# Dot layer of a graph network: TensorE's single jobs behind the products with weights instead of in front of them

## The chip, the cores and the metric

The kernel runs on one core of a Trainium2 chip, as one launch. The metric is the device time of the launch in microseconds; the time shown is the median of three runs. In what follows PE is TensorE (matmuls; PEld its weight loads), DVE is VectorE, ACT is ScalarE, POOL is GpSimd and SP is SyncE, whose queue starts the transfers. Every engine takes its own instructions in the order in which they are written; a semaphore wait holds whatever stands behind it on that engine.

## The reference

Four graph layers run one after the other over `x` (16 batches, 1024 nodes, 64 features) with one adjacency matrix of 1024 x 1024; each ends with a residual and a layer norm. Only the last one, the dot layer, is touched. Its core, cut:

```python
def _gat_layer(h, mask, b):
    scores = jnp.einsum('...nd,...md->...nm', h, h)
    scores = jnp.where(mask, scores, NEG)
    attn = jax.nn.softmax(scores, axis=-1)
    return jnp.einsum('...nm,...md->...nd', attn, h) + b
...
h = jnp.einsum('bnc,hdc->bhnd', x, Wh)               # 4 heads
out_h = _gat_layer(h, mask[None, None], bh[None, :, None, :])
cat = jnp.transpose(out_h, (0, 2, 1, 3)).reshape(B, N, H * D)
z = jax.nn.leaky_relu(cat, negative_slope=0.2)
h2 = jnp.einsum('bnk,dk->bnd', z, Wo)
out2 = _gat_layer(h2, mask[None], bo)                # second attention
z2 = jax.nn.leaky_relu(out2, negative_slope=0.2)
...                                                  # layer norm, gamma, beta
```

## The kernel before

The dot layer is written out by hand with semaphores, each engine's program on its own. A batch is 20 steps of attention. The four heads are two pairs; a pair takes eight steps, one per tile of 128 nodes: steps s0 to s7 for the first pair, r0 to r7 for the second. The second attention takes four steps, e0 to e3, of two node tiles each, and these stand at the end of the steps of the following batch (after its r7). So the order is s0 to s7, r0 to r7, e0 to e3, then s0 of the next batch. Batch 0 has no e steps, and the last batch's second attention is a tail behind the loop.

In a step four things happen to one tile, and each has two halves:

- PE writes the scores into two PSUM tiles (`scores_heads`, L1330 to L1336; `scores_second`, L1354 to L1363).
- ACT takes the exponential of each half (`weights`, L1183 or L1190).
- DVE multiplies each half by the adjacency mask (`mask_heads`, L1034; `mask_second`, L1041).
- PE multiplies the values by the masked weights into `ps_out` (`multiply`: L1378 in `multiply_heads`, L1392 in `multiply_second`).

The last is one step late: in step q, PE computes the scores of q and the products of q - 1 (`Before(st)`). The weights lie in a ring of four buffers.

Beside this there are single jobs, one of a kind per batch and pair, which all write the one PSUM tile `ps_prep` and hand over to ACT or DVE. `jobs(st)` holds PE's, by the step's name:

- `make_g` (L1274 to L1280) at s5 for the second pair and at e1 for the next batch's first pair (at r2 in batch 0). `g` is the heads' weight product applied to x. DVE multiplies it by x (`multiply_g`, L996, tile `products`) **ahead of the two masks of the same step**.
- `norm_g` (L1287) in the step after that (s6, e2): it adds the norms from `products`. ACT then rounds g (`round_g`, L1143), and DVE takes the rest (`lower_g`, L1001) a step later (s7, e3), again ahead of the masks.
- `make_heads` (L1295) at s0 and r5, followed by ACT's `slope_heads` (L1158) and, one step later, DVE's `leaky_heads` (L1013).
- `make_h` (L1305) at r0, `norm_h` (L1318) at r1, `turn_values` (L1313) at r2, `turn_x` (L1265) at r3.

DVE's order in a step, cut to the two lines that matter:

```python
if at == "s5":
    multiply_g(b, st.s, 1)
...
mask_heads(st, 0)
```

At s0 DVE also divides the second attention's sums (`divide_second`, L1047) between the two masks; it waits until the products of e3 are done. POOL does the layer norms of the batch before.

Of the kernel before, what the change touches and what calls it, by code (L numbers as in the profile page):

```python
# [29 lines left out]
def wait(engine, semaphore, count):  # L30

    if not isinstance(count, int) or count > 0:
        engine.wait_ge(semaphore, count)
# [647 lines left out]
def dot_layer(nc, stage, keep, ins, out):  # L681

    with ExitStack() as stack:
# [129 lines left out]
        with nc.Block() as block:  # L813
# [430 lines left out]
            def _(pe):  # L1244
# [25 lines left out]
                def make_g(b, s, pair):  # L1270

                    pe.wait_ge(x_low_ready, 2 * (b + 1))
                    for h in range(HALVES):
                        pe.matmul(ps_prep[:, cols(h)], form_high[rows(h), pair, :], x_high[s][rows(h), cols(h)],  # L1274
                                  start=True, stop=False)
                    for h in range(HALVES):
                        pe.matmul(ps_prep[:, cols(h)], form_low[rows(h), pair, :], x_high[s][rows(h), cols(h)],
                                  start=False, stop=False)
                    for h in range(HALVES):
                        last = pe.matmul(ps_prep[:, cols(h)], form_high[rows(h), pair, :], x_low[s][rows(h), cols(h)],  # L1280
                                         start=False, stop=True)
                    last.then_inc(g_full, 1)

                def norm_g(b, pair):
                    pe.wait_ge(products_ready, PAIRS * b + pair + 1)
                    for h in range(HALVES):
                        last = pe.matmul(ps_prep[:, cols(h)], minus_sum[:, :], products[:, cols(h)], start=False,  # L1287
                                         stop=True, skip_group_check=True)
                    last.then_inc(norm_full, 1)

                def make_heads(b, pair):
                    pe.wait_ge(mixture_ready, HALVES * (PAIRS * b + pair + 1))
                    for half in range(HALVES):
                        for g in range(2):
                            last = pe.matmul(ps_prep[rows(g ^ half), cols(half)], post[rows(g), pair, :],  # L1295
                                             mixture[pair][rows(g), cols(half)], start=True, stop=True,
                                             skip_group_check=True)
                    last.then_inc(heads_full, 1)
# [17 lines left out]
                def norm_h(n):  # L1316
                    pe.wait_ge(h_squares_ready, n + 1)
                    pe.matmul(ps_prep[:, cols(1)], minus_sum[:, :], h_squares[:, :], start=True, stop=True)\  # L1318
                      .then_inc(h_norm_full, 1)
# [47 lines left out]
                def multiply_heads(st):  # L1367
                    if st.t == 0 and st.phase == 0 and not st.first:
                        if st.has_ended:
                            pe.wait_ge(mixed_ready, st.b - 1)  # L1370
                        else:
                            pe.wait_ge(mixture_ready, HEADS * st.b)
                    if st.t == 0 and st.phase == 1:
                        pe.wait_ge(mixture_ready, HEADS * st.b + 2)
                    for half in range(HALVES):
                        pe.wait_ge(weights_ready, st.item + half + 1)
                        for g in range(2):
                            last = pe.matmul(ps_out[rows(g), cols(half)], x_stage[st.s][:, st.t, g, :],  # L1378
                                             weights[st.slot + half][:, cols(g)], start=(st.t == 0),
                                             stop=(st.t == TILES - 1), skip_group_check=True)  # L1380
                        last.then_inc(weights_used, 1)

                def multiply_second(q, slot, n, p, wait_out):
                    if p == 0:
                        pe.wait_ge(h_values_ready, n + 1)
                        wait_out()
                    for u in range(2):
                        t = 2 * p + u
                        pe.wait_ge(weights_ready, 2 * q + u + 1)
                        for i in range(TILES):  # L1390
                            for c in range(COLS):
                                last = pe.matmul(ps_out[c * SIDE:(c + 1) * SIDE, i * WIDE:i * WIDE + AUG],  # L1392
                                                 weights[slot + u][:, i * P + c * SIDE:i * P + (c + 1) * SIDE],
                                                 h_values[:, t, :], start=(t == 0 and i % PER_BANK == 0),
                                                 stop=(t == TILES - 1), skip_group_check=True)
                        last.then_inc(weights_used, 1)

                def multiply(st):
                    if st.phase == SECOND:
                        multiply_second(st.q, st.slot, st.b - 1, st.t,  # L1400
                                        lambda: pe.wait_ge(mixture_ready, HEADS * (st.b + 1)))
                    else:
                        multiply_heads(st)

                def jobs(st):
                    at, ended, b, s = st.name, st.has_ended, st.b, st.s
                    if at == ("s0" if ended else "s2") and not st.first:
                        pe.wait_ge(g_low_ready, PAIRS * b + 1)
                        pe.wait_ge(cat_ready, PAIRS * b - 1)
                        make_heads(b - 1, 1)  # L1410
                    if at == "s5":
                        pe.wait_ge(g_low_ready, PAIRS * b + 1)
                        wait(pe, cat_ready, PAIRS * b)
                        make_g(b, s, 1)
                    if at == "s6":
                        norm_g(b, 1)
                    if at == "r0" and not st.first:
                        pe.wait_ge(g_low_ready, PAIRS * b + 2)
                        make_h(b - 1)
                    if at == "r1" and not st.first:  # L1420
                        norm_h(b - 1)
                    if at == "r2" and not st.first:
                        turn_values(b - 1)
                    if at == ("r0" if st.first else "r3") and not st.last:
                        pe.wait_ge(g_low_ready, PAIRS * b + 2)
                        if not st.first:
                            pe.wait_ge(h_norm_ready, b)
                            pe.wait_ge(h_values_ready, b)
                        turn_x(b + 1, 1 - s)
                    if at == ("r2" if st.first else "e1") and not st.last:  # L1430
                        if not st.first:
                            pe.wait_ge(cat_ready, PAIRS * b + 1)
                        make_g(b + 1, 1 - s, 0)
                    if at == ("r3" if st.first else "e2") and not st.last:
                        norm_g(b + 1, 0)
                    if at == ("r6" if st.first else "r5"):
                        if st.first:
                            pe.wait_ge(g_low_ready, PAIRS + 1)
                        elif not st.last:
                            pe.wait_ge(x_low_ready, 2 * (b + 2))  # L1440
                        else:
                            pe.wait_ge(h_norm_ready, b)
                            pe.wait_ge(h_values_ready, b)
                        make_heads(b, 0)

                def run(st):
                    starts_all = st.starts and st.first
                    before = None if starts_all else Before(st)
                    if st.phase == SECOND:
                        scores_second(st.q, st.b - 1, st.t, before.phase != SECOND)  # L1450
                    else:
                        scores_heads(st, before is None or before.phase != SECOND)
                    jobs(st)
                    if before is not None:
                        multiply(before)

                turn_x(0, 0)
                make_g(0, 0, 0)
# [468 lines left out]
```

## Time and profile before

| what | value |
|---|---|
| median of 3 runs | 2091.6 us (2090.79 to 2094.11) |
| the profiled execution's own time | 2092.67 us |
| its span, first to last instruction | 2090.9 us |
| mean granted TensorE clock | 0.959 |
| PE, DVE, ACT, POOL busy, share of the span | 91%, 78%, 60%, 28% |

The dot layer takes up the stretch from about 760 us to the end. One batch of it, from one e1 to the next, takes 80.7 us, and the batches repeat to a few hundredths of a microsecond. The lines of the timeline show the start (us from the span's start), the duration, the engine, the line, and in brackets how long the engine had stood idle before and on whom it had waited. Where several instructions of one kind follow each other the timeline merges them (x2, x8) into one line.

### The profile page before, as it was taken

What the parts mean: (1) busy time and instruction counts of PE and PEld (TensorE: products, weight loads), DVE (VectorE), ACT (ScalarE), POOL (GpSimd) and SP (SyncE); (2) the same over time, 40 slices, a digit from 0 to 9 for tenths busy, and PEclk for the clock granted to TensorE, in tenths of its full rate; (3) what the DMA queues carried; (4) which work ended last, traced back from release to release, by engine and by line L of the source; (5) the groups of instructions that cost most, each with busy time, mean ns of one, the idle gap of its engine ahead of it and who ended that gap; (6) DMA issues with size and microseconds to landing.
All of it is one profiled execution on the core that took longest, in us unless ns stands there. A gap on an engine that the chain in (4) does not pass through costs nothing.

```text
span 2090.9 us, 51901 instructions
## 1 busy us (share of the span) xinstructions
PE 1913.1 (91%) x22356; PEld 1186.8 (57%) x22356; DVE 1626.3 (78%) x1913; ACT 1250.6 (60%) x2298; POOL 587.9 (28%) x453
## 2 busy tenths in 40 slices
PE   6999759995999659999999999999999999999983
PEld 4888637774888534455455455455455554554543
DVE  3999828874999657787887887888888888878863
ACT  3677756652777636655656656656656656656552
POOL 0233238872223300021221311212212212212214
PEclk8999969997999879999999999999999999999996
DMA  6000000000000000001101001000011010010010
GB/s 162 3 4 3 3 1 1 1 1 2 4 3 3 2 5 20 24 12 37 27 12 37 21 17 37 22 17 27 13 36 27 12 37 27 12 37 27 12 38 20
DMA packets 50348, 42.20 MB, mean 20 GB/s; under 512 B 33096, under 2 KB 36744, under 8 KB 50120
## 3 DMA queue, kind: packets, MB, share of 16 engines
q1 hardware_dynamic: 50120, 38.89, 6.8%
q8 instruction: 176, 2.88, 0.6%
q14 instruction: 52, 0.43, 0.1%
HBM read 25.76 MB, written 4.72 MB: 15 GB/s over the span
## 4 chain that ended last, share of the span: by engine, by line
PE 57%; DVE 5%; POOL 1%; issue 1%; ACT 0%; DMA 0%; SPq 0%; ACTq 0%; POOLq 0%; DVEq 0%
PE fourth_ps_out L1378 21%; PE fourth_ps_scores L1330 7%; PE fourth_ps_out L1392 6%; PE fourth_ps_scores L1333 5%; PE fourth_ps_scores L1336 5%; DVE fourth_weights L1034 3%; PE fourth_ps_scores L1354 2%; PE fourth_ps_prep L1295 2%; PE fourth_ps_prep L1305 2%; PE fourth_ps_scores L1363 1%; PE fourth_ps_scores L1357 1%; PE fourth_ps_scores L1360 1%; PE fourth_ps_prep L1287 1%; PE fourth_ps_prep L1265 1%; DVE fourth_cat L1013 1%
## 5 line engine op out<-in xcount | busy, mean ns | idle before, releaser
L1034 DVE TENSOR_TENSOR fourth_weights<-fourth_weights,keep_mask 128x1024 f32<-128x1024 f32 x512 | 666.5, 1342 | 109.2 <-ACT fourth_weights L1183 107.2
L1183 ACT ACTIVATE fourth_weights<-fourth_ps_scores 128x1024 f32<-128x1024 f32 x512 | 497.3, 1024 | 357.9 <-PE fourth_ps_scores L1336 337.2
L1378 PE MATMUL fourth_ps_out<-fourth_weights,fourth_x_stage 128*64 128x512 f32 x2048 | 498.0, 605 | 4.4 <-DVE fourth_weights L1034 4.4
L1378 PEld LDWEIGHTS fourth_ps_out<-fourth_weights,fourth_x_stage 128*64 128x64 f32 x2048 | 124.3, 136 | 250.4 <-issue 217.1
L1330 PE MATMUL fourth_ps_scores<-fourth_g_high,fourth_x_high 64*128 64x512 f32 x1024 | 230.1, 446 | 2.6 <-DVE fourth_g_low L1001 2.4
L1330 PEld LDWEIGHTS fourth_ps_scores<-fourth_g_high,fourth_x_high 64*128 64x128 f32 x1024 | 96.2, 184 | 201.3 <-issue 101.4
L1333 PE MATMUL fourth_ps_scores<-fourth_g_high,fourth_x_low 64*128 64x512 f32 x1024 | 202.7, 392 | 0.0
L1336 PE MATMUL fourth_ps_scores<-fourth_g_low,fourth_x_high 64*128 64x512 f32 x1024 | 201.6, 390 | 0.0
L1190 ACT ACTIVATE fourth_weights<-fourth_ps_scores 128x1024 f32<-128x1024 f32 x128 | 125.2, 1026 | 113.3 <-PE fourth_ps_scores L1363 113.3
L1041 DVE TENSOR_TENSOR fourth_weights<-fourth_weights,keep_mask 128x1024 f32<-128x1024 f32 x128 | 153.1, 1237 | 43.3 <-ACT fourth_weights L1190 43.3
L434 DVE SCALAR_TENSOR_TENSOR first_weights<-first_ps_row,first_gain,keep_mask 128x1024 f32<-128x1024 f32 x128 | 159.3, 1267 | 2.5 <-ACT first_ps_row L535 2.5
L434 DVE SCALAR_TENSOR_TENSOR third_weights<-third_ps_row,third_gain,keep_mask 128x1024 f32<-128x1024 f32 x128 | 159.3, 1267 | 2.5 <-ACT third_ps_row L535 2.5
L900 POOL TENSOR_TENSOR fourth_biased<-fourth_mixed,fourth_rows_in 128x512 f32<-128x512 f32 x16 | 33.3, 2084 | 439.4 <-DVE fourth_mixed L1049 439.4
L648 PE MATMUL first_ps_out<-first_values,first_weights 128*64 128x65 f32 x4096 | 139.8, 224 | 9.2 <-DVE first_weights L434 7.3
L648 PE MATMUL third_ps_out<-third_values,third_weights 128*64 128x65 f32 x4096 | 139.7, 224 | 9.2 <-DVE third_weights L434 7.3
L1392 PEld LDWEIGHTS fourth_ps_out<-fourth_h_values,fourth_weights 128*64 128x64 f32 x4096 | 124.6, 138 | 29.9 <-issue 28.9
L648 PEld LDWEIGHTS first_ps_out<-first_values,first_weights 128*64 128x64 f32 x4096 | 127.4, 138 | 20.1 <-DVE first_weights L434 13.9
L648 PEld LDWEIGHTS third_ps_out<-third_values,third_weights 128*64 128x64 f32 x4096 | 127.3, 138 | 20.1 <-DVE third_weights L434 14.1
L1392 PE MATMUL fourth_ps_out<-fourth_h_values,fourth_weights 128*64 128x65 f32 x4096 | 133.3, 223 | 0.9 <-DVE fourth_weights L1041 0.9
L1336 PEld LDWEIGHTS fourth_ps_scores<-fourth_g_low,fourth_x_high 64*128 64x128 f32 x1024 | 96.8, 185 | 23.0
L1333 PEld LDWEIGHTS fourth_ps_scores<-fourth_g_high,fourth_x_low 64*128 64x128 f32 x1024 | 96.8, 186 | 11.1
L996 DVE TENSOR_TENSOR fourth_products<-fourth_ps_prep,fourth_x_high 128x1024 fp32r<-128x1024 f32 x32 | 39.2, 1224 | 42.8 <-PE fourth_ps_prep L1280 42.8
(264 smaller groups left out, 3010.1 us busy)
## 6 DMA issues: line engine op xcount, KB each, us to landing
fourth_recip_wide<-recip_out SPq DMA_DIRECT2D x128, 128.0 KB, 3.0
setup_adj<-in_adj SPq DMA_DIRECT2D x8, 512.0 KB, 6.8
fourth_h_high<-fourth_h_high SPq DMA_DIRECT2D x32, 128.0 KB, 2.9
fourth_h_low<-fourth_h_low SPq DMA_DIRECT2D x32, 128.0 KB, 2.5
out<-keep_x SPq DMA_DIRECT2D x16, 256.0 KB, 2.6
dens_out<-fourth_mixture SPq DMA_DIRECT2D x64, 4.0 KB
keep_x<-in_x SPq DMA_DIRECT2D x1, 512.0 KB, 11.1
fourth_dens<-dens_out SPq DMA_DIRECT2D x32, 8.0 KB, 1.6
```

The lines of the kernel that those rows point to most:

```text
L434: dve.scalar_tensor_tensor(out=weights[t % RING][:, :], in0=ps_row[s][:, :], scalar=gain[s][:, t:t + 1], in1=keep.mask[:, t, :].bitcast(F3 ...
L648: last = pe.matmul(ps_out[part, i * WIDE:i * WIDE + AUG], weights[t % RING][:, i * P + c * SIDE:i * P + (c + 1) * SIDE], values[s][:, t, 0 ...
L1034: dve.tensor_tensor(buf, buf, keep.mask[:, st.t, cols(half)].bitcast(F32).unsqueeze(1) .to_broadcast([P, 2, HALF]), ALU.mult).then_inc(wei ...
L1041: dve.tensor_tensor(buf[:, :], buf[:, :], keep.mask[:, 2 * p + u, :].bitcast(F32), ALU.mult)\
L1183: act.activation(weights[st.slot + half][:, :], ps_scores[half][:, :], ACT.Exp)\
L1190: act.activation(weights[slot + u][:, :], ps_scores[u][:, :], ACT.Exp).then_inc(exp_ready, 2)
L1295: last = pe.matmul(ps_prep[rows(g ^ half), cols(half)], post[rows(g), pair, :], mixture[pair][rows(g), cols(half)], start=True, stop=True, ...
L1330: pe.matmul(ps_scores[half][:, cols(g)], x_high[s][rows(g), nodes], g_high[pair][rows(g), cols(half)], start=True, stop=False)
L1333: pe.matmul(ps_scores[half][:, cols(g)], x_low[s][rows(g), nodes], g_high[pair][rows(g), cols(half)], start=False, stop=False)
L1336: last = pe.matmul(ps_scores[half][:, cols(g)], x_high[s][rows(g), nodes], g_low[pair][rows(g), cols(half)], start=False, stop=True)
L1378: last = pe.matmul(ps_out[rows(g), cols(half)], x_stage[st.s][:, st.t, g, :], weights[st.slot + half][:, cols(g)], start=(st.t == 0), stop ...
L1392: last = pe.matmul(ps_out[c * SIDE:(c + 1) * SIDE, i * WIDE:i * WIDE + AUG], weights[slot + u][:, i * P + c * SIDE:i * P + (c + 1) * SIDE] ...
```

## The change

In `run` of PE's program two statements change places: the products of the step before now stand ahead of the jobs of this step. All other engines' programs stay as they were, word for word.

```diff
                         scores_heads(st, before is None or before.phase != SECOND)
-                    jobs(st)
                     if before is not None:
                         multiply(before)
+                    jobs(st)
```

In ten of the 20 steps of a batch `jobs` holds something. First place: PE at s5 and s6 of batch 3. `fourth_scores0/1` are the two score tiles, `fourth_weights0` to `3` the ring; the rows stand in program order, and the number at the end is how many of a kind follow each other. Before, the end of s5's scores, the job, the products of s4, and the first row of s6:

```order
L1336 MATMUL fourth_ps_scores1<-fourth_g_low0,fourth_x_high1 128x512 x2
L1274 MATMUL fourth_ps_prep<-fourth_x_high1,fourth_form_high 128x512 x2
L1277 MATMUL fourth_ps_prep<-fourth_x_high1,fourth_form_low 128x512 x2
L1280 MATMUL fourth_ps_prep<-fourth_x_low1,fourth_form_high 128x512 x2
L1378 MATMUL fourth_ps_out<-fourth_weights0,fourth_x_stage1 64x512 x2
L1378 MATMUL fourth_ps_out<-fourth_weights1,fourth_x_stage1 64x512 x2
L1330 MATMUL fourth_ps_scores0<-fourth_g_high0,fourth_x_high1 128x512 x2
```

The same place with the change:

```order
L1336 MATMUL fourth_ps_scores1<-fourth_g_low0,fourth_x_high1 128x512 x2
L1378 MATMUL fourth_ps_out<-fourth_weights0,fourth_x_stage1 64x512 x2
L1378 MATMUL fourth_ps_out<-fourth_weights1,fourth_x_stage1 64x512 x2
L1274 MATMUL fourth_ps_prep<-fourth_x_high1,fourth_form_high 128x512 x2
L1277 MATMUL fourth_ps_prep<-fourth_x_high1,fourth_form_low 128x512 x2
L1280 MATMUL fourth_ps_prep<-fourth_x_low1,fourth_form_high 128x512 x2
L1330 MATMUL fourth_ps_scores0<-fourth_g_high0,fourth_x_high1 128x512 x2
```

`make_g` has moved behind the four products of s4. One step on, at s6, the products of s5 (from `fourth_weights2` and `3`) and `norm_g`, before:

```order
L1336 MATMUL fourth_ps_scores1<-fourth_g_low0,fourth_x_high1 128x512 x2
L1287 MATMUL fourth_ps_prep<-fourth_products,fourth_minus_sum 128x512 x2
L1378 MATMUL fourth_ps_out<-fourth_weights2,fourth_x_stage1 64x512 x2
L1378 MATMUL fourth_ps_out<-fourth_weights3,fourth_x_stage1 64x512 x2
L1330 MATMUL fourth_ps_scores0<-fourth_g_high0,fourth_x_high1 128x512 x2
```

and with the change:

```order
L1336 MATMUL fourth_ps_scores1<-fourth_g_low0,fourth_x_high1 128x512 x2
L1378 MATMUL fourth_ps_out<-fourth_weights2,fourth_x_stage1 64x512 x2
L1378 MATMUL fourth_ps_out<-fourth_weights3,fourth_x_stage1 64x512 x2
L1287 MATMUL fourth_ps_prep<-fourth_products,fourth_minus_sum 128x512 x2
L1330 MATMUL fourth_ps_scores0<-fourth_g_high0,fourth_x_high1 128x512 x2
```

The products of s5 now follow s6's scores directly, and `norm_g` follows them. DVE's rows at the same place (end of s4, s5 and s6 of batch 3) are the same in both kernels:

```order
L105 TENSOR_SCALAR fourth_inner_minus_mean<-fourth_inner_sums 128x8
L996 TENSOR_TENSOR fourth_products<-fourth_ps_prep,fourth_x_high1 128x1024
L1034 TENSOR_TENSOR fourth_weights2<-fourth_weights2,keep_mask 128x1024
L1034 TENSOR_TENSOR fourth_weights3<-fourth_weights3,keep_mask 128x1024
L1034 TENSOR_TENSOR fourth_weights0<-fourth_weights0,keep_mask 128x1024
L1034 TENSOR_TENSOR fourth_weights1<-fourth_weights1,keep_mask 128x1024
```

L996 reads what `make_g` writes, and the masks of `fourth_weights2` and `3` (step s5) stand behind it.

## Rows read from the trace of the kernel before

**Rows 1.** Windows: from:to, length, busy (count) by engine, clock, DMA share, GB/s.

```profile
242.00:257.00 15.00, 10.01 (x299) 9.07 (x294) 11.83 (x17) 7.67 (x32) 5.32 (x5) 1.00 0.01 2
900.00:2000.00 1100.00, 1095.63 (x9370) 572.37 (x9370) 915.74 (x874) 673.30 (x779) 258.89 (x151) 1.00 0.09 24
2042.00:2045.80 3.80, 3.80 (x18) 3.20 (x20) 0.72 (x1) 1.09 (x2) 0.00 (x0) 0.50 0.00 0
```

**Rows 2.** Waits of the dot layer (880 us on): total us, times, longest.

```profile
DVE fourth_products L996 <- PE fourth_ps_prep L1280: 37.4, 28, 2.1
...
PE fourth_ps_out L1378 <- DVE fourth_weights L1034: 4.4, 13, 0.3
```

**Rows 3.** Timeline of PE, steps s4, s5 and start of s6.

```profile
1237.80 0.50 PE L1330 MATMUL fourth_ps_scores<-fourth_g_high,fourth_x_high 64*128 64x512 f32 x2
1238.14 0.40 PE L1333 MATMUL fourth_ps_scores<-fourth_g_high,fourth_x_low 64*128 64x512 f32 x2
...
1239.38 1.94 PE L1378 MATMUL fourth_ps_out<-fourth_weights,fourth_x_stage 128*64 128x512 f32 x8
1241.25 0.51 PE L1330 MATMUL fourth_ps_scores<-fourth_g_high,fourth_x_high 64*128 64x512 f32 x2
...
1242.76 0.39 PE L1274 MATMUL fourth_ps_prep<-fourth_x_high,fourth_form_high 64*128 64x512 f32 x2
...
1245.41 0.50 PE L1330 MATMUL fourth_ps_scores<-fourth_g_high,fourth_x_high 64*128 64x512 f32 x2
```

**Rows 4.** Timeline of DVE, step s5.

```profile
1243.66 1.22 DVE L996 TENSOR_TENSOR fourth_products<-fourth_ps_prep,fourth_x_high 128x1024 fp32r<-128x1024 f32 x1 [0.58 <-PE fourth_ps_prep L1280]
1244.80 2.35 DVE L1034 TENSOR_TENSOR fourth_weights<-fourth_weights,keep_mask 128x1024 f32<-128x1024 f32 x2
```

**Rows 5.** Timeline of PE, steps e1 to e3.

```profile
1208.66 0.50 PE L1354 MATMUL fourth_ps_scores<-fourth_h_high 64*128 64x512 f32 x2
...
1210.62 0.39 PE L1274 MATMUL fourth_ps_prep<-fourth_x_high,fourth_form_high 64*128 64x512 f32 x2
...
1213.43 0.50 PE L1354 MATMUL fourth_ps_scores<-fourth_h_high 64*128 64x512 f32 x2
...
1216.14 2.09 PE L1392 MATMUL fourth_ps_out<-fourth_h_values,fourth_weights 128*64 128x65 f32 x64
1218.16 0.50 PE L1354 MATMUL fourth_ps_scores<-fourth_h_high 64*128 64x512 f32 x2
...
1220.22 2.09 PE L1392 MATMUL fourth_ps_out<-fourth_h_values,fourth_weights 128*64 128x65 f32 x64
```

**Rows 6.** Timeline of DVE, step e1.

```profile
1211.52 1.22 DVE L996 TENSOR_TENSOR fourth_products<-fourth_ps_prep,fourth_x_high 128x1024 fp32r<-128x1024 f32 x1 [2.09 <-PE fourth_ps_prep L1280]
1212.66 2.35 DVE L1041 TENSOR_TENSOR fourth_weights<-fourth_weights,keep_mask 128x1024 f32<-128x1024 f32 x2
```

**Rows 7.** Timeline of all engines, steps s0 to s2.

```profile
1223.83 1.09 PE L1295 MATMUL fourth_ps_prep<-fourth_mixture,fourth_post 64*64 64x512 f32 x8
...
1224.36 1.23 DVE L1034 TENSOR_TENSOR fourth_weights<-fourth_weights,keep_mask 128x1024 f32<-128x1024 f32 x1 [1.48 <-ACT fourth_weights L1183]
...
1226.99 0.21 DVE L1047 RECIPROCAL fourth_recip<-fourth_ps_out 128x8 f32<-128x8 f32 x1 [1.40 <-PE fourth_ps_out L1392]
...
1228.97 1.22 DVE L1013 TENSOR_TENSOR fourth_cat<-fourth_ps_prep,fourth_sloped 128x1024 f32<-128x1024 f32 x1
...
1233.33 1.08 PE L1378 MATMUL fourth_ps_out<-fourth_weights,fourth_x_stage 128*64 128x512 f32 x4 [0.33 <-DVE fourth_weights L1034]
```

**Rows 8.** Timeline of ACT, steps s6 and s7.

```profile
1248.29 1.03 ACT L1143 ACTIVATE fourth_g_high<-fourth_ps_prep 128x1024 fp32r<-128x1024 f32 x1
1250.58 1.94 ACT L1183 ACTIVATE fourth_weights<-fourth_ps_scores 128x1024 f32<-128x1024 f32 x2 [1.25 <-PE fourth_ps_scores L1336]
```

**Rows 9.** Timeline of DVE, masks of step r0.

```profile
1255.09 4.27 DVE L1034 TENSOR_TENSOR fourth_weights<-fourth_weights,keep_mask 128x1024 f32<-128x1024 f32 x2 [0.17 <-ACT fourth_weights L1183]
```

**Rows 10.** Timeline of PE, first layer: a wait at full clock.

```profile
243.43 1.15 PE L635 MATMUL first_ps_out<-first_mean_row,keep_empty 128*64 128x65 f32 x32 [1.13 <-DVE first_mixed L444]
```

## The prediction

> **What bounds the kernel now.** I read the windows first. Over the 1,100 us from 900 to 2000, which is all dot layer, PE is busy for 1,095.63 us at a granted clock of 1.00, while DVE is busy for 915.74 us and ACT for 673.30 [rows 1]. A busy PE need not be at its peak, so next I read the timeline of PE for gaps and for the distance from one start to the next. A plain step, without a job, is as regular as clockwork: scores from 1237.80, products from 1239.38, next scores at 1241.25 [rows 3]. That is 1.58 us for the scores and 1.87 for the products, 3.45 a step. The waits say the same: PE waited for masked weights 13 times in the whole layer, for 4.4 us in all, and each of these is the 0.33 us at one place of the batch [rows 2, 7]. So PE's own work sets the time. The change takes none of it away, and the most that it can win is these 4.4 us. What it can lose is any new wait on PE, since PE has nothing to make it up with. The work to do is therefore to follow, job by job, who gets his input later.
>
> **What moves.** In a step with a job, the products of the step before start earlier by the job's length, and the job's result comes later by the products' length, 1.87 us in the s and r steps. In the e steps scores take 2.06 us (1218.16 to 1220.22) and products 2.02 (1216.14 to 1218.16) [rows 5]. No instruction is added or removed and no DMA moves. SP's queue follows ACT's and DVE's tiles, which it gets hundredths to some 2 us earlier or later, and nobody is near to waiting for it.
>
> **The two places where it costs.** `make_g` is the only job whose reader stands *ahead of the masks of the same step* on DVE. DVE is already waiting for it today: 28 waits of up to 2.1 us, 37.4 us in all [rows 2]. These waits cost nothing now, because PE asks for the masked weights a whole step later.
>
> *Step s5.* Today s5's scores start at 1241.25 and `make_g` at 1242.76 [rows 3]; `products` start at 1243.66, the masks at 1244.80, and both masks are done at 1244.80 + 2.35 = 1247.15, the first at 1244.80 + 1.22 = 1246.02 (one undisturbed mask takes 1.22 to 1.23) [rows 4, 7]. With the change `make_g` starts at 1241.25 + 1.58 + 1.87 = 1244.70, which is 1.94 later. The first pair of such matmuls behind products holds PE for 0.34 us (1237.80 to 1238.14), the others for 0.23 (the remaining 1.17 of 1.51 over five pairs) [rows 3]; behind products that falls on `make_g` instead of on the next scores, so 0.11 more, 2.05 later in all. So `products` start at 1245.71, the masks are done at 1248.07 and 1249.20. PE's total up to the scores of s6 is the same, they start at 1245.41 as now [rows 3], and as `norm_g` no longer stands ahead of them, the products of s5 are due at 1245.41 + 1.58 = 1246.99. Their weights are there at 1248.07 plus the 0.05 or so of a handover (taken from `products`: the last pair of `make_g` starts at 1242.76 + 2 x 0.23 and lasts 0.39, to 1243.61, and `products` start at 1243.66): a wait of 1.13. The first half of the products lasts 0.93, to 1249.05; the second mask is done at 1249.25 with its handover: 0.20 more. **1.33 us** a time. Put shortly: the weights have 1.6 us to spare at this place now, the job in front of them gave 0.7 of that, and the delay is 2.05.
>
> *Step e1.* `make_g` starts at 1210.62 today [rows 5] and at 1208.66 + 2.06 + 2.02 = 1212.74 with the change, 2.12 later, with the 0.11 2.23. The masks, from 1212.66 [rows 6], are then done at 1216.11 and 1217.24. The products of e1 are due at 1213.43 + 2.06 = 1215.49 and start at 1216.16: 0.67. Half of 2.02 later, at 1217.17, they want the second mask, which is there at 1217.29: 0.12. **0.79 us** a time.
>
> Queued behind the waiting products are `norm_g` and the next scores, behind them `round_g` on ACT and `lower_g` on DVE. At s6 `norm_g` then ends at about 1250.95, against a `round_g` at 1248.29 today [rows 8]; `round_g` is done at 1252.0, about when ACT could begin with the exponentials of s7, for which PE, 1.33 late, makes the scores some 1.3 us later than today's 1250.58 [rows 8]. `lower_g` ends near 1253.5, ahead of r0's scores at 1254.3, which need it. One step of slack swallows the rest; I find no third wait there.
>
> **The other jobs.** Their readers stand behind the exponentials (ACT) or a step later (DVE), so they have that step as cover. `make_heads` at r5 comes 1.87 later; ACT's `slope_heads` then ends just as the scores of r6 are ready, `leaky_heads` 0.2 later than now, and the masks of r6 keep over 0.4 us in hand. At r0 the products of s7 come ahead of `make_h`, so ACT copies the mixture 1.8 earlier and rounds h 0.4 earlier than now. `norm_h`, `turn_values` and `turn_x` leave 0.5 us or more everywhere. If such a cover were gone, each would cost its overrun once a batch.
>
> **What it gives back.** At s0 the products of e3 no longer stand behind `make_heads` (1.09 us [rows 7]), so DVE's `divide_second`, which waits for them (1.40 us idle at 1226.99 [rows 7]), starts 1.0 earlier, and so do `leaky_heads` and the masks of s1. `leaky_heads` now starts at 1228.97 [rows 7] and will be bound by `slope_heads` at 1228.0. The 0.33 us wait at 1233.33 [rows 7] goes: 0.33 x 14 batches, 4.6 us (4.4 recorded).
>
> **The sum.** s5 occurs in 16 batches, and batch 0 has the same order once more at r2: 17 x 1.33 = 22.6. e1 occurs in batches 1 to 14: 14 x 0.79 = 11.1. Less 4.6: +29.1 us. The profiled execution took 2092.67 us by its own time, 1.07 above the median of 2091.6, so I forecast 2121.8 for it and **2121 us** for the median.
>
> What the trace can't show is what a job costs with other neighbours: seven of the ten jobs a batch (all but `make_g` twice and `make_h`, which have the shapes of the scores and of the products) get products ahead and scores behind instead of the reverse. A change of neighbours shows as 0.11 us above; 7 x 16 x 0.11 = 12 us either way. I take nothing, as each order has one change from scores' shape and one back to it, and keep 2109 to 2133 for the range.
>
> **The rivals.**
>
> *It gets faster, 2086 to 2087.* If the products' head start is all that matters, only the 4.6 us go: 2087. It needs the first mask of s5 to be done by 1246.99, that is a delay of 0.97 or less, where I get 2.05; it would hold if `products` could start before all of `make_g` is done. Against it: DVE's 0.58 and 2.09 idle ahead of L996 end with the last matmul of `make_g` [rows 4, 6]. 4 in 100.
>
> *Only one of the places costs.* If the handover or the masks are a little quicker at e1, s5 alone costs: 2091.6 + 22.6 - 4.6 = 2110; and if s5's second half were free as well, 2106. 8 in 100.
>
> *POOL's work meets other masks.* Two masks take 2.35 us undisturbed but 4.27 at r0, beside POOL's layer norm [rows 4, 9]. With s5 and s6 late, this meeting moves to the masks of s7, whose second half has only 0.2 us in hand by my times. If it slips by 0.8 in the 14 batches with a layer norm: 11 more, 2132. 8 in 100.
>
> *The clock falls.* PE stands still 31 times. In the tail the clock was 0.50 for 3.80 us [rows 1], the lower of the two levels (1.2 of 2.4 GHz), which loses 1.9 us of work. If every wait led to such a stretch, 31 x 1.9 = 59 more: 2180. Against it: in the first layer PE stood still for 1.13 us at 242.3 [rows 10], and the clock stayed at 1.00 for the 15 us around, in which PE was busy for only 10 [rows 1]. 3 in 100. The Trainium skill, page "TensorE: Matmul & The Clock Gate", section "A second HAM failure mode: psum-queue depth-cycling", tells of a kernel whose short but frequent idles between groups of matmuls were enough to make the clock go up and down; by that rule the time would be this rival's 2180, while the trace as far as it goes (clock 1.00 over those 15 us with several waits) speaks for no fall.
>
> **How the numbers follow.** The main case, two waits a batch, has 77 in 100. A difference below 0.2% (about 4 us) can't be told from none here. The fast rival lies at the edge of that, so I split it: faster 0.02, same 0.03 with a little for a chain that hides both waits, slower 0.95. The range takes the neighbours' 12 us to both sides of 2121 and the one-place and POOL rivals: 2106 to 2134. It leaves out the clock and the fast case.
>
> **What would show it.** Right: the waits list PE L1378 behind DVE L1034 some 17 times at about 1.1 us (and again at 0.2), PE L1392 behind DVE L1041 14 times at about 0.7; DVE's idle ahead of L996 grows by 2 us each, to some 2.6 and 4.2; the 0.33 at s2 is gone; a batch takes 82.5 us instead of 80.7. Wrong: PE idle elsewhere (s7, r6), PE's busy time itself changed, the clock below 1.00 between 900 and 2000, or a DVE that doesn't wait longer.

## The result

The changed kernel takes 2122.46 us (median of 4 runs, 2121.86 to 2123.58) against 2092.12 for the kernel before in the same comparison: a ratio of 1.0145, 95% interval 1.0127 to 1.0162. The forecast was 2121, slower. The profiled execution spans 2120.1 us, 29.2 more than the 2090.9 of before.

The windows of the changed kernel, over 1,120 us of the dot layer (from:to, length, busy and count of PE, PEld, DVE, ACT and POOL, then the clock, DMA share, GB/s):

```profile
900.00:2020.00 1120.00, 1096.44 (x9396) 573.01 (x9396) 918.91 (x871) 677.38 (x776) 247.22 (x150) 1.00 0.09 24
```

The clock stays at 1.00, so nothing is lost there. PE is now idle for 23.6 us of this stretch, against 4.4 of 1,100 before [rows 1]. The waits of the changed kernel's dot layer from 880 us on (engine, line and whom it waited for: us in total, times, longest) say where:

```profile
DVE fourth_products L996 <- PE fourth_ps_prep L1280: 97.5, 28, 4.3
...
PE fourth_ps_out L1378 <- DVE fourth_weights L1034: 15.2, 14, 1.1
...
PE fourth_ps_out L1392 <- DVE fourth_weights L1041: 9.1, 15, 0.9
```

DVE waits 60 us longer for `make_g` than before (97.5 against 37.4 [rows 2]), and PE has two new waits behind it (of the 15 for L1041, 14 are new; the longest, 0.9, lies in the tail, and the kernel before has it too). PE's timeline at s5 and s6, which answers to [rows 3]:

```profile
1251.98 0.50 PE L1330 MATMUL fourth_ps_scores<-fourth_g_high,fourth_x_high 64*128 64x512 f32 x2
...
1253.58 1.94 PE L1378 MATMUL fourth_ps_out<-fourth_weights,fourth_x_stage 128*64 128x512 f32 x8
1255.45 0.50 PE L1274 MATMUL fourth_ps_prep<-fourth_x_high,fourth_form_high 64*128 64x512 f32 x2
...
1256.25 0.40 PE L1330 MATMUL fourth_ps_scores<-fourth_g_high,fourth_x_high 64*128 64x512 f32 x2
...
1258.87 2.21 PE L1378 MATMUL fourth_ps_out<-fourth_weights,fourth_x_stage 128*64 128x512 f32 x8 [1.08 <-DVE fourth_weights L1034]
1261.01 0.73 PE L1287 MATMUL fourth_ps_prep<-fourth_products,fourth_minus_sum 128*128 128x512 f32 x2
1261.67 0.50 PE L1330 MATMUL fourth_ps_scores<-fourth_g_high,fourth_x_high 64*128 64x512 f32 x2
```

and DVE's there, which answers to [rows 4]:

```profile
1256.45 1.22 DVE L996 TENSOR_TENSOR fourth_products<-fourth_ps_prep,fourth_x_high 128x1024 fp32r<-128x1024 f32 x1 [2.65 <-PE fourth_ps_prep L1280]
1257.60 4.62 DVE L1034 TENSOR_TENSOR fourth_weights<-fourth_weights,keep_mask 128x1024 f32<-128x1024 f32 x4
```

Read from the start of s5's scores, 1251.98: `make_g` comes after 3.47 us (before 1.51), `products` after 4.47 (before 2.41), the first mask after 5.62 (before 3.55). The first mask ends about 1.22 later, at 1258.82, and PE, which had been ready since about 1257.7, starts the products at 1258.87. They then take 2.14 us to the next start instead of 1.87, since their second half waits for the second mask. PE at e1 and e2, the counterpart of [rows 5]:

```profile
1223.19 0.51 PE L1274 MATMUL fourth_ps_prep<-fourth_x_high,fourth_form_high 64*128 64x512 f32 x2
...
1223.99 0.40 PE L1354 MATMUL fourth_ps_scores<-fourth_h_high 64*128 64x512 f32 x2
...
1226.61 2.29 PE L1392 MATMUL fourth_ps_out<-fourth_h_values,fourth_weights 128*64 128x65 f32 x64 [0.58 <-DVE fourth_weights L1041]
1228.83 0.73 PE L1287 MATMUL fourth_ps_prep<-fourth_products,fourth_minus_sum 128*128 128x512 f32 x2
1229.49 0.49 PE L1354 MATMUL fourth_ps_scores<-fourth_h_high 64*128 64x512 f32 x2
```

and at s2, where [rows 7] had a wait, it has none:

```profile
1241.61 0.50 PE L1330 MATMUL fourth_ps_scores<-fourth_g_high,fourth_x_high 64*128 64x512 f32 x2
...
1243.19 1.94 PE L1378 MATMUL fourth_ps_out<-fourth_weights,fourth_x_stage 128*64 128x512 f32 x8
1245.06 0.50 PE L1330 MATMUL fourth_ps_scores<-fourth_g_high,fourth_x_high 64*128 64x512 f32 x2
```

The surest measure of a step is the distance from the start of its scores to the start of the next step's. All 20 steps in this way, medians over the batches, from the starts of the first L1330 or L1354 in PE's timeline; those not named differ from the kernel before by 0.03 us or less in every kernel of this table. The last five columns are experiments below, with a capital E; a small e is a step.

| step | before | after | E1 | E2 | E3 | E4 | E8 |
|---|---|---|---|---|---|---|---|
| s2 | 4.01 | 3.45 | 3.45 | 3.45 | 4.01 | 3.45 | 3.45 |
| s5 and s6 | 8.27 | 9.69 | 8.27 | 8.26 | 9.02 | 9.03 | 9.03 |
| r0 | 5.16 | 5.17 | 5.19 | 5.19 | 5.19 | 5.58 | 5.17 |
| e1 and e2 | 9.50 | 10.38 | 9.51 | 9.51 | 9.71 | 9.71 | 9.71 |

So s5 and s6 cost 1.42 us, e1 and e2 0.88, and s2 gives 0.56 back. r2 and r3 of batch 0 cost 1.42 like s5 and s6; the give-back occurs in 13 batches (2 to 14). 17 x 1.42 + 14 x 0.88 - 13 x 0.56 = 24.1 + 12.3 - 7.2 = 29.2 us, as much as the spans differ. What is left cancels: the first step starts 0.95 us earlier, and the other steps and the tail are 0.9 us longer in all.

### The profile page after: what moved, and what is told of

Its sections match the earlier page's. It is cut to its first block, busy times and chain, and to the rows that moved or that the text cites. A ratio compares the mean times of both kernels' runs of the same rounds, so it can differ in the third digit from the quotient of the medians.

```text
span 2120.1 us, 51901 instructions
## 1 busy us (share of the span) xinstructions
PE 1920.4 (91%) x22356; PEld 1189.0 (56%) x22356; DVE 1632.0 (77%) x1913; ACT 1258.0 (59%) x2298; POOL 577.9 (27%) x453
## 4 chain that ended last, share of the span: by engine, by line
PE 58%; DVE 5%; POOL 1%; issue 0%; ACT 0%; DMA 0%; SPq 0%; POOLq 0%; ACTq 0%; DVEq 0%
PE fourth_ps_out L1378 22%; PE fourth_ps_scores L1330 8%; PE fourth_ps_out L1392 6%; PE fourth_ps_scores L1333 5%; PE fourth_ps_scores L1336 5%; DVE fourth_weights L1034 2%; DVE fourth_products L996 2%; PE fourth_ps_prep L1295 2%; PE fourth_ps_scores L1354 2%; PE fourth_ps_prep L1305 1%; PE fourth_ps_scores L1357 1%; PE fourth_ps_scores L1363 1%; PE fourth_ps_scores L1360 1%; PE fourth_ps_prep L1287 1%; DVE fourth_weights L1041 1%; PE fourth_ps_prep L1265 1%
## 5 line engine op out<-in xcount | busy, mean ns | idle before, releaser
L1330 PE MATMUL fourth_ps_scores<-fourth_g_high,fourth_x_high 64*128 64x512 f32 x1024 | 228.6, 443 | 2.4 <-DVE fourth_g_low L1001 2.4
L1330 PEld LDWEIGHTS fourth_ps_scores<-fourth_g_high,fourth_x_high 64*128 64x128 f32 x1024 | 96.2, 184 | 163.2 <-ACT fourth_weights L1183 80.5
L1041 DVE TENSOR_TENSOR fourth_weights<-fourth_weights,keep_mask 128x1024 f32<-128x1024 f32 x128 | 152.0, 1237 | 17.1 <-ACT fourth_weights L1190 17.0
L996 DVE TENSOR_TENSOR fourth_products<-fourth_ps_prep,fourth_x_high 128x1024 fp32r<-128x1024 f32 x32 | 39.2, 1225 | 109.6 <-PE fourth_ps_prep L1280 109.6
```

Source lines behind the costliest of these rows:

```text
L996: dve.tensor_tensor(products[:, :], ps_prep[:, :], x_high[s][:, :].bitcast(F32), ALU.mult)\
L1041: dve.tensor_tensor(buf[:, :], buf[:, :], keep.mask[:, 2 * p + u, :].bitcast(F32), ALU.mult)\
L1330: pe.matmul(ps_scores[half][:, cols(g)], x_high[s][rows(g), nodes], g_high[pair][rows(g), cols(half)], start=True, stop=False)
```

## The experiments

Theory A is the prediction's: the loss is the two places with `make_g`, because DVE has `multiply_g` ahead of the masks. Rival B: every job behind the products costs its share, through its new neighbours or its late readers on ACT. Rival C: `norm_g`'s new place, with `round_g` and `lower_g` behind it, is what costs. In all of them `run` of PE's program is written so:

```diff
-                    jobs(st)
+                    at = st.name
+                    in_front = ...
+                    if in_front:
+                        jobs(st)
                     if before is not None:
                         multiply(before)
+                    if not in_front:
+                        jobs(st)
```

and only the condition differs, but for E2, which leaves PE's program as changed. The figure for the kernel before in the expectations is about 2092. It came out at 2091.40 beside E1 to E4, 2092.36 beside E5 to E7, and 2092.53 beside E8.

**E1, `make_g` alone back in front.**

```diff
+                    in_front = at == "s5" or at == ("r2" if st.first else "e1")
```

> The changed kernel, but make_g alone (s5, e1, and r2 of batch 0) stands in front of the products again; the other eight jobs stay behind. Theory A (only make_g's steps cost, because multiply_g stands ahead of the masks on DVE): the waits at s6 and e2 go, the give-back at s2 (0.55 us a batch, 14 batches, read from step to step) stays: 2092 - 8 = 2084 us, 2082 to 2087. Rival B (every job behind the products costs its share, about 38 us over ten jobs): 2122 less two tenths of 38 = 2114. Rival C (norm_g's new place and what hangs on it, round_g and lower_g, is what costs): about 2120, since norm_g stays behind.

Measured: 2084.95 us, ratio to the kernel before 0.9968 (0.9956 to 0.9981). One kind of job, put back, takes away the whole loss, while the others, `norm_g` among them, still stand behind the products. B and C, which wanted 2114 and 2120, fall.

**E2, PE's order as changed, the reader on DVE behind its masks.**

```diff
-                    if at == "s5":
-                        multiply_g(b, st.s, 1)
...
-                    if at == ("r2" if st.first else "e1") and not st.last:
-                        multiply_g(b + 1, 1 - st.s, 0)
...
                         mask_heads(st, 1)

+                    if at == "s5":
+                        multiply_g(b, st.s, 1)
+                    if at == ("r2" if st.first else "e1") and not st.last:
+                        multiply_g(b + 1, 1 - st.s, 0)
```

> The changed kernel with PE's order as it is, all jobs behind; on DVE multiply_g moves behind the two masks of its step. Theory A: the masks no longer wait for make_g, the products of s5 and e1 find their weights, norm_g (due some 1.9 us after that) finds the products ready at about the time of the second mask's end plus 1.22: 2084 us, 2082 to 2088, as with make_g in front. Rival B and rival C, for which DVE's order is nothing: 2122.

Measured: 2085.35 us, ratio 0.9968 (0.9956 to 0.9979). PE's program is that of the changed kernel to the last instruction, and the loss is gone. DVE at s5 in this kernel:

```profile
1240.49 3.04 DVE L1034 TENSOR_TENSOR fourth_weights<-fourth_weights,keep_mask 128x1024 f32<-128x1024 f32 x2 [0.30 <-ACT fourth_weights L1183]
1243.45 1.21 DVE L996 TENSOR_TENSOR fourth_products<-fourth_ps_prep,fourth_x_high 128x1024 fp32r<-128x1024 f32 x1
1244.64 2.36 DVE L1034 TENSOR_TENSOR fourth_weights<-fourth_weights,keep_mask 128x1024 f32<-128x1024 f32 x2
```

and PE:

```profile
1241.84 0.50 PE L1274 MATMUL fourth_ps_prep<-fourth_x_high,fourth_form_high 64*128 64x512 f32 x2
...
1244.10 1.94 PE L1378 MATMUL fourth_ps_out<-fourth_weights,fourth_x_stage 128*64 128x512 f32 x8
1245.97 0.73 PE L1287 MATMUL fourth_ps_prep<-fourth_products,fourth_minus_sum 128*128 128x512 f32 x2
```

The masks of s5 begin at 1240.49, before `make_g` itself (1241.84); `products` follow at 1243.45 without a wait, are done at 1244.66, and `norm_g` wants them only at 1245.97. So it is the place of the reader in DVE's queue that makes a late `make_g` dear. The windows of this kernel show no idle of PE in 1,100 us:

```profile
900.00:2000.00 1100.00, 1100.00 (x9408) 576.31 (x9408) 940.54 (x881) 684.14 (x783) 253.13 (x153) 1.00 0.09 25
```

**E3, `make_g` alone behind, everything else as before.**

```diff
+                    in_front = not (at == "s5" or at == ("r2" if st.first else "e1"))
```

> The kernel before with make_g alone moved behind the products; norm_g and the other jobs stay in front. Theory A: norm_g fills 0.66 us of each wait, so s5 and s6 cost 1.42 - 0.66 = 0.76 (17 times) and e1 and e2 0.88 - 0.66 = 0.22 (14 times), and nothing is given back at s2: 2092 + 13 + 3 = 2108, 2103 to 2111. Rival B: two tenths of 38: 2100. Rival C: 2092.

Measured: 2109.58 us, ratio 1.0084 (1.0070 to 1.0098), as theory A has it. In the table the 1.42 shrinks to 0.75 and the 0.88 to 0.21: `norm_g` (0.66 us) now runs while PE would have waited.

**E4, `norm_g` alone back in front.**

```diff
+                    in_front = at == "s6" or at == ("r3" if st.first else "e2")
```

> The changed kernel with norm_g alone (s6, e2, and r3 of batch 0) in front of the products again. Theory A: norm_g is done while PE would wait for the masks, 0.66 us less in each of 31 places: 2122 - 20 = 2102, 2098 to 2105; the waits of L1378 behind DVE's masks shrink to about 0.4 and those of L1392 to nothing. Rival B: 2114. Rival C: 2084.

Measured: 2108.72 us, ratio 1.0077 (1.0065 to 1.0090). This lies above theory A's 2098 to 2105. At s5 to s6 and e1 to e2 the table shows what A expected (0.76 and 0.21), but r0 is 0.41 longer, in 14 batches. DVE's masks, POOL and PE from the products of s7 on, in batch 4 of this kernel:

```profile
1097.09 7.64 DVE L1034 TENSOR_TENSOR fourth_weights<-fourth_weights,keep_mask 128x1024 f32<-128x1024 f32 x4
1097.86 1.36 POOL L907 TENSOR_TENSOR fourth_normed<-fourth_inner_centred,fourth_inner_rstd 128x512 f32<-128x512 f32 x1
...
1099.08 1.08 PE L1378 MATMUL fourth_ps_out<-fourth_weights,fourth_x_stage 128*64 128x512 f32 x4
1099.29 2.14 POOL L910 TENSOR_TENSOR fourth_outer_centred<-fourth_normed,fourth_rows_in 128x512 f32<-128x512 f32 x1
1100.35 1.08 PE L1378 MATMUL fourth_ps_out<-fourth_weights,fourth_x_stage 128*64 128x512 f32 x4 [0.19 <-DVE fourth_weights L1034]
1101.26 1.89 PE L1305 MATMUL fourth_ps_prep<-fourth_cat,fourth_wo_stack 128*64 128x512 f32 x8
```

The four masks of s7 and r0 take 7.64 us beside POOL's layer norm, where four at s5 and s6 of the changed kernel take 4.62, and the second half of the products waits for the second of them. Before the change `make_h` stood in front of these products and hid that. 14 x 0.41 = 5.7 us is the excess over A's 2102, to within 1 us. No run took POOL's work away, but batch 1 has none at this place: no layer norm is due there yet. The same four masks of E4 there, and then the second mask of s7 in batch 6 of the kernel before and of the changed kernel:

```profile
853.27 4.62 DVE L1034 TENSOR_TENSOR fourth_weights<-fourth_weights,keep_mask 128x1024 f32<-128x1024 f32 x4
...
1252.86 2.07 DVE L1034 TENSOR_TENSOR fourth_weights<-fourth_weights,keep_mask 128x1024 f32<-128x1024 f32 x1
...
1265.19 2.07 DVE L1034 TENSOR_TENSOR fourth_weights<-fourth_weights,keep_mask 128x1024 f32<-128x1024 f32 x1
```

Without POOL's work the four take 4.62, and r0 of that batch is 5.17 long, as before. (Two short instructions of the layer norm on DVE, L119 and L122, are missing there too.) So the masks are long where POOL works beside them, and the 0.41 comes with it. This is the prediction's third rival. But the prediction had this meeting move to s7 with the change, and it was there already: the second mask of s7 takes 2.07 us in all three kernels. What differs is when PE asks for it. In the changed kernel PE comes 0.66 us later through `norm_g` and finds it ready, in E4 it has to wait. The Trainium skill, page "SBUF — State Buffer", section "Terms", says that DVE and GpSimd share a pair of ports that one of them holds for a whole instruction while the other is blocked; the 7.64 against 4.62 agrees with it.

**E5, `make_g` back in front at e1 only.**

```diff
+                    in_front = at == "e1"
```

> The changed kernel with make_g in front at e1 alone (14 times); at s5 (and r2 of batch 0) it stays behind. Theory A: the 0.88 us a batch of e1 and e2 go, the 1.42 of s5 and s6 stay: 2122.5 - 12.3 = 2110, 2107 to 2113. Rival B (each job the same share of 38 us): 2118.5. If the two places were not additive, that is if the wait at e2 only moved on to another place: 2122.

Measured: 2109.59 us, ratio 1.0079 (1.0064 to 1.0093). The two places add up: without e1's the loss is 12.9 us smaller (2122.46 less 2109.59), for 14 x 0.88 = 12.3.

**E6, one job of the kernel before moved: `make_heads` at s0.**

```diff
+                    in_front = at != ("s0" if st.has_ended else "s2")
```

> The kernel before with the one job make_heads at s0 (s2 in batch 1) moved behind the products. Theory A: the wait at s2 goes, 0.55 us a batch by the distance of steps, in 14 batches: 2092 - 7.7 = 2084, 2082 to 2087. By the recorded gap alone (0.33 us): 2087.5. Rival B: 2092 + 4 = 2096. If the wait at s2 has another cause (POOL): 2092.

Measured: 2085.11 us, ratio 0.9967 (0.9955 to 0.9979). This one job is the whole of the give-back: E1 and E2, with eight and ten jobs behind, are no faster. The 7.2 us of the distance of steps is what the times show (2092.36 less 2085.11 is 7.3), rather than the 4.4 of the recorded gaps. The interval of the ratio, 4.4 to 9.4 us, only just reaches those 4.4; the step at s2, 3.45 instead of 4.01 in 13 batches, decides.

`make_heads` alone does not make the wait, though. In batch 15 of the kernel before it stands in front of the products too, and s2 has no wait (3.45). The second mask of s1 in batch 6 and in batch 15 of that kernel, and what POOL does beside the first of the two:

```profile
1230.15 2.05 POOL L895 COPY fourth_x_stage<-keep_x 128x1008 f32<-128x1008 f32 x1
1231.23 2.04 DVE L1034 TENSOR_TENSOR fourth_weights<-fourth_weights,keep_mask 128x1024 f32<-128x1024 f32 x1
...
1957.13 1.22 DVE L1034 TENSOR_TENSOR fourth_weights<-fourth_weights,keep_mask 128x1024 f32<-128x1024 f32 x1
```

L895 is POOL's copy of x for the next batch, which the last batch doesn't have. Both masks start 9.0 us after the scores of s0; the one beside the copy takes 2.04 us instead of 1.22, and PE waits for it at 1233.33 [rows 7]. So the wait needs two things, `make_heads`, which puts the masks late, and POOL's copy, which makes one of them long. In E6 a mask of s1 is still long (2.02), but they all come 0.9 us earlier, and PE finds them ready.

**E7, the five jobs of r0 to r5 behind.**

```diff
+                    in_front = at[0] != "r" or st.first
```

> The kernel before with the five jobs of r0 to r5 (make_h, norm_h, turn_values, turn_x, make_heads) moved behind the products, from batch 1 on; batch 0 as before. Theory A: their readers have a step of cover and their new neighbours cost nothing: 2092, 2089 to 2095. Rival B: half of 38 us: 2111. The prediction's bound for neighbours (0.11 us each for four of the five, 15 batches): up to 7 us either way, 2085 to 2099.

Measured: 2092.14 us, ratio 1.0000 (0.9991 to 1.0010). The new neighbours of these five jobs cost nothing that the interval would show, and neither do their later readers.

**E8, `norm_g` and `make_h` in front.**

```diff
+                    in_front = at == "s6" or at == ("r3" if st.first else "e2") or at == "r0" and not st.first
```

(In the expectation e4 is the run E4.)

> The kernel of e4_norm_in_front with one more job in front of the products again: make_h at r0 (15 batches). e4 came out 5 us above its expectation, and its step r0 is 0.41 us longer than in both other kernels in 14 batches, with PE waiting for the masks of s7. If that is the masks of s7, slowed beside POOL's layer norm, with no make_h in front of the products of s7 any more to hide them: make_h's 1.8 us cover them again, r0 goes back to 5.17, and the time to 2108.7 - 5.8 = 2103, 2100 to 2105. If the excess of e4 is spread over other places or only one between the chips of the runs: 2108.

Measured: 2102.48 us, ratio 1.0048 (1.0035 to 1.0062), and r0 is back at 5.17. So the miss of E4 was the uncovered wait at s7's products. PE in this kernel, with `make_h` between the scores of r0 and the products of s7 and no wait:

```profile
1096.00 1.94 PE L1305 MATMUL fourth_ps_prep<-fourth_cat,fourth_wo_stack 128*64 128x512 f32 x8
1097.77 1.89 PE L1378 MATMUL fourth_ps_out<-fourth_weights,fourth_x_stage 128*64 128x512 f32 x8
```

Three kernels beat both: E1, E2 and E6, all at 2085 us, 0.3% below the kernel before. E6 moves the least. With them PE has no wait left in the steps of the dot layer.

## Why the prediction was right, point by point

- **PE is the bound, and only new waits count.** Shown: the busy work is the same, 29.2 us are three changes of waits, and without waits (E2) the time is that of PE's own work.
- **s5 and s6, 1.33 us a time.** 1.42 measured, 17 times. The delay of `products` was right to 0.01 (2.05 forecast, 2.06 measured against the start of s5), the wait of the first half to 0.02 (PE starts 6.89 after s5's scores, forecast 6.87). The rest is 0.07 in the second half (0.20 forecast, 2.14 less 1.87 measured).
- **e1 and e2, 0.79 us a time.** 0.88 measured, 14 times. Here too the second half is the larger part of the miss: 0.12 forecast, 0.20 measured (2.22 from 1226.61 to 1228.83, for the 2.02 of undisturbed products).
- **The give-back, 0.33 us in 14 batches.** The place and the job were right; the term was mis-sized: 0.56 in 13 batches, 7.2 us instead of 4.6. The 14th, batch 15, has no wait to give back, because the other part of its cause, POOL's copy, is missing there (E6); the prediction's working has no POOL at this place. The 0.33 is the gap between two records, and that is not all that PE lost; the step of before is 4.01 long where its neighbours without a job are 3.45 to 3.47 (in [rows 3], 3.45). The forecast 29.1 against 29.2 therefore owes something to luck: the losses came out 2.7 us larger and the gain 2.6 us larger.
- **No third wait, one step of slack swallows the rest.** Right for the changed kernel: s7 and every later step are as long as before. E4 shows how little was in hand at s7.
- **Neighbours, nothing taken, 12 us either way allowed.** E7 measured nothing (its interval is 2 us either way, for five of the ten jobs), and the lengths of r1 to r5 in the table's kernels agree.
- **The clock.** 1.00 throughout, over 31 waits of up to 1.1 us. So these idles, 0.6 to 1.1 us twice a batch, leave the higher level (2.4 GHz) as it is. The rule of the Trainium skill, page "TensorE: Matmul & The Clock Gate", section "A second HAM failure mode: psum-queue depth-cycling", on short and frequent idles did not show here; the measurement decides. The price of the rival was read wrongly: 3.80 us is only the length of the window in [rows 1], and the low stretch in the tail of the kernel before is longer, as another window shows:

```profile
2039.40:2046.00 6.60, 4.71 (x23) 3.70 (x23) 0.92 (x1) 1.89 (x3) 0.00 (x0) 0.50 0.22 50
```

With a fall at each wait the time would thus have been above 2180, further still from 2122.

DVE's idle ahead of L996 is 2.65 and 4.31 us; 2.6 and 4.2 were forecast. A batch takes 82.4 us; 82.5 was forecast.

## What to carry to other kernels

When an engine's order is changed, ask of each moved job not only who reads its result and when, but what stands behind that reader in the reader's own queue: a late result is dear where its reader blocks work for somebody else, and free where the reader stands last or a step later. A job that gives may stand beside one that takes, so move them one at a time: here one job of ten brought all of the gain, and two cost five times as much (36.4 against 7.2 us). Where a late input can't be avoided, moving its reader behind the urgent work (E2) is as good as bringing it early (E1).

## What the runs showed that was not expected

A gap in PE's records understates a wait: 0.33 us recorded where the step grew by 0.56, 0.19 where it grew by 0.41 (E4), each time 0.22 to 0.23 short. The Trainium skill, page "Perfetto Trace Analysis", section "Tensor Engine Instruction (MATMUL, LD_WEIGHTS)", says that the end of a matmul in the profile is estimated and not observed. The trace fits that: recorded ends lie behind the start of the next row (1253.58 + 1.94 = 1255.52 against 1255.45). Starts are the safer measure. And the batches repeat so closely (away from the first and last ones a step's length differs by 0.04 us or less from batch to batch) that a difference of 0.1 us in one step is a finding, while the times of whole runs scatter by 2 to 5 us.

Both small waits of this case, the one at s2 before and the one at s7's products in E4, are behind a mask that takes over 2 us beside POOL's work, and both are missing in the one comparable batch without that work (batch 15, batch 1). A batch at the edge that lacks one engine's share is a control that costs no run.
